# A counting sort of graph edges: the rank of an edge as one maximum over raised counts, and a row table projected with four row buffers and ScalarE copies

## The chip, the cores and the metric

The kernel runs on one core of one Trainium2 chip. The metric is the device time of one execution in microseconds (us). A span is the part of it from the first to the last profiled instruction. TensorE multiplies matrices into PSUM, VectorE, ScalarE and GpSimd work elementwise, SyncE (SP) issues most DMAs.

## The reference, cut to what matters

The model has two layers of graph aggregation, attention-like mixing and a mixture of experts, over 6250 nodes of 256 channels and 200000 edges (src, dst, weight). The change touches only what the first aggregation needs:

```python
xn = layernorm(x)                      # (6250, 256)
x_proj = xn @ W.T                      # the row table
msgs = edge_weight[:, None] * x_proj[src]
out = segment_sum(msgs, dst, num_segments=6250)
```

## The kernel before

`sort_edges_and_table` (line 277) runs first. It sorts the edges by the tile of 125 nodes that holds their src (50 tiles, called bins), writes the projected table to DRAM, and counts whether all edges fit. Behind it a gather stage, two expert stages and their neighbours read the table and the sorted edges; if an edge did not fit, other code sorts again (`scatter_edges` and on).

**The sort.** The edges lie on 128 partitions as 35 groups of 45 columns. A step takes one column of 18 groups (first half, 45 steps) or 17 (second half, 45 steps); these 90 are the main steps. For each group the step finds every edge's rank within its bin and moves the edge to the slot of that rank. Step i is spread over the engines:

- VectorE `build(i)` (line 454): a one-hot of the bin, 128 x 900 bf16 (18 groups x 50 bins), two steps ahead.
- TensorE `before(i)` (line 634): two matmuls with `half_matrix`, ones above the diagonal, add to PSUM banks 0 and 1, for every partition, how many edges of lower partitions fall in each bin. `add(i, rest_matrix)` then adds what lacks to a full column count, so the counts stand ready for the next step.
- VectorE `pick(i)` (line 468): the counts in PSUM times the one-hot. VectorE `rank(i)` (line 474): the sum over the 50 bins, which is the count in the edge's own bin, its rank.
- VectorE `spread(i)` (line 485): compares the rank with a row of numbers (`iota`, in PSUM bank 7), over the window of slots that the column can reach (17 to 109 of 128), and so makes a one-hot of the slot.
- GpSimd (line 407): two products, key and weight times the bin's one-hot, into one of two payload buffers, when the place of two steps ago is done.
- TensorE `place(i)` (line 647): for each group one fp32 matmul (two in the trace) of payload and slot one-hot, into banks 2 to 6.

The order on each engine is written out. VectorE's is pick(i), spread(i-1), rank(i), build(i+2), and in steps 8 to 57 the layer norm statistics of one x tile (line 501). TensorE's is rest(i), when `multiplied` says that pick(i) is done, before(i+1), place(i-1). At the end of a half VectorE keeps the overflow of the counts (line 507) and TensorE clears the banks; ScalarE copies the placed edges out. Ranks of the last 12 columns of a half are kept in `late_ranks`: 24 late steps (lines 523 to 533) place those that overflowed, with bases in PSUM.

**The table.** VectorE computes mean and rstd, normalises row groups 0 and 1 (`rows`, line 536; a group is two tiles, there are 25), then runs checks over the sorted edges (lines 552 to 571). TensorE waits for the sum of these checks (`filled`, line 693), adds it over the partitions (line 695), and only then turns the first group (`turn_rows`, line 697). In the loop of line 572 VectorE copies a group's product from PSUM (line 576) and normalises group g+2 into the buffer that group g left; TensorE turns group g+1 and multiplies group g (line 713); ScalarE copies the turned tiles to SBUF (line 617); SP stores the group's 250 KB, 125 rows of partitions, into the table (line 383), from one of two buffers.

```python
            for g in range(G):                                  # VectorE, line 572
                dve.wait_ge(table_done, g + 1)
                if g > 1:
                    dve.wait_ge(table_out[g % 2], 16 * (g // 2))
                nc.vector.tensor_copy(table_sb[g % 2][0:T, :, :], ps[0:T, 2 + g % 2, :] ...).then_inc(table_ready, 1)
                if g + 2 < G:
                    rows(g + 2)
```

Of the kernel before, what the change touches and what calls it, by code (L numbers as in the profile page):

```python
# [276 lines left out]
def sort_edges_and_table(nc, m, sem, a):  # L277
# [44 lines left out]
        sem("base_out"), sem("slots_out"), sem("slots_turned"), sem("edges_kept"), sem("filled_counted"), sem("filled_summed"))  # L322
    xn_ready, xn_turned, xT_ready, table_done, table_ready, table_out = (
        sem("xn0"), sem("xn0_turned"), sem("xT0"), sem("table0_done"), sem("table0_ready"), [sem(f"table0_out{n}") for n in range(2)])
    xn = [m.work[:, 2 + 2 * n:4 + 2 * n, :] for n in range(2)]
    xT = [m.work[:, 6 + 2 * n:8 + 2 * n, 0:GN] for n in range(2)]
    table_sb = [m.work[:, 10 + 2 * n:12 + 2 * n, :] for n in range(2)]
    X_LOADS = 5 + 5 + 7 + 8
    x_dram = a["x"].rearrange("(t p) d -> p t d", p=T)
    iota = ps[:, 7, 0:P]  # L330
    dst_key = m.dst.bitcast(F32)
    win_key, win_lew = m.win_key[:, 0:WIN_CHUNKS], m.win_lew[:, 0:WIN_CHUNKS, :]
    bases = small[0:1, 240:240 + WG]
# [20 lines left out]
    with nc.Block() as block:  # L354
# [57 lines left out]
        def _(dve):  # L412
# [7 lines left out]
            chain.did(nc.vector.memset(m.win_key[:, WIN_CHUNKS:], 0.0))  # L420
            chain.did(nc.vector.memset(m.win_lew[:, WIN_CHUNKS:, :], 0.0))
            dve.wait_ge(made, 7)
            chain.did(nc.vector.tensor_copy(half_matrix, tri))
            chain.did(nc.vector.tensor_scalar(rest_matrix, tri, -1.0, 1.0, ALU.mult, ALU.add))
            dve.wait_ge(edges_in, 16 * 9)
# [15 lines left out]
            dve.wait_ge(base_taken, 1)  # L441
            dve.wait_ge(prepared, SET_UP)
            dve.wait_ge(iota_out, 1)

            def build(i):

                half, c = steps[i]
                if i > 2:
                    dve.wait_ge(paid, 2 * (i - 2))
                    if i - 3 < MAIN:  # L450
                        dve.wait_ge(all_counted, i - 2)
                    else:
                        dve.wait_ge(multiplied, i - 2)
                nc.vector.tensor_tensor(hots[:, i % 3, :].rearrange("p (g b) -> p g b", b=NT),
                                        by_group(bins)[:, half * HG:(half + 1) * HG, c].unsqueeze(2).to_broadcast([P, HG, NT]),
                                        iota[:, 0:NT].unsqueeze(1).to_broadcast([P, HG, NT]), ALU.is_equal).then_inc(hot_ready, 1)

            def pick(i):

                half, c = steps[i]  # L460
                if i < MAIN:
                    dve.wait_ge(counted, i + 1)
                else:
                    dve.wait_ge(hot_ready, i + 1)
                banks = 0 if i < MAIN else 2 * half
                if i > 1:
                    dve.wait_ge(ranked, i - 1)
                nc.vector.tensor_tensor(products[:, i % 2, :].rearrange("p (a n) -> p a n", a=2), ps[:, banks:banks + 2, 0:HG * NT // 2],
                                        hots[:, i % 3, :].rearrange("p (a n) -> p a n", a=2), ALU.mult).then_inc(multiplied, 1)

            def rank(i):

                dve.wait_ge(multiplied, i + 1)
                nc.vector.tensor_reduce(rank_of(i), products[:, i % 2, :].rearrange("p (g b) -> p g b", b=NT), AX.X, ALU.add).then_inc(ranked, 1)

            def spread(i):

                half, c = steps[i]
                n, (lo, hi) = groups[half], window(i)
                dve.wait_ge(ranked, i + 1)  # L480
                if i >= MAIN:
                    chain.link(nc.vector.tensor_tensor(rank_of(i), rank_of(i), late_ranks[:, half, c - LATE, :], ALU.add))
                if i > 1:
                    dve.wait_ge(placed, i - 1)
                nc.vector.tensor_tensor(slots[:, i % 2, 0:n, 0:hi - lo], iota[:, lo:hi].unsqueeze(1).to_broadcast([P, n, hi - lo]),  # L485
                                        rank_of(i)[:, 0:n].unsqueeze(2).to_broadcast([P, n, hi - lo]), ALU.is_equal).then_inc(slots_ready, 1)

            build(0)
            build(1)
            for i in range(MAIN):  # L490
                pick(i)
                if i:
                    spread(i - 1)
                rank(i)
                if i + 2 < MAIN:
                    build(i + 2)
                t = i - 8
                if t == 0:
# [19 lines left out]
            chain.link(nc.vector.tensor_tensor(over, scan, over, ALU.subtract))  # L518
            nc.vector.tensor_scalar(over, over, -float(P), None, ALU.add).then_inc(based, 1)
            spare = slots[:, 0, :, :].rearrange("p g n -> p (g n)")[:, 0:late_count]  # L520
            chain.link(nc.vector.tensor_scalar(spare, late, float(P), 4096.0, ALU.is_lt, ALU.mult))
            chain.link(nc.vector.tensor_tensor(late, late, spare, ALU.add))
            build(MAIN)
            build(MAIN + 1)
            dve.wait_ge(base_out, 4)
            for i in range(MAIN, len(steps)):
                pick(i)
                if i > MAIN:
                    spread(i - 1)
                rank(i)  # L530
                if i + 2 < len(steps):
                    build(i + 2)
            spread(len(steps) - 1)
# [1 line left out]

            def rows(g):

                if g > 1:
                    dve.wait_ge(xn_turned, g - 1)
                for k in range(2):  # L540
                    normalise(nc, m, xn[g % 2][0:T, k, :], g, k).then_inc(xn_ready, 1)

            dve.wait_ge(turned, BATCHES)
            rows(0)
            rows(1)
            dve.wait_ge(kept, 2 * (BATCHES + 1))
            dve.wait_ge(placed, len(steps))
            spare, count = m.region[:, 0:CHUNKS], small[:, 0:1]
# [20 lines left out]
            chain.did(nc.vector.tensor_scalar(local, node, P - 1, None, ALU.bitwise_and))  # L569
            chain.link(nc.vector.tensor_scalar(m.dst, node, 7, None, ALU.arith_shift_right))  # L570
            chain.link(nc.vector.tensor_copy(m.lew[:, 0:CHUNKS, 0], local))
            for g in range(G):
                dve.wait_ge(table_done, g + 1)
                if g > 1:
                    dve.wait_ge(table_out[g % 2], 16 * (g // 2))
                nc.vector.tensor_copy(table_sb[g % 2][0:T, :, :], ps[0:T, 2 + g % 2, :].rearrange("p (k d) -> p k d", k=2)).then_inc(table_ready, 1)
                if g + 2 < G:
                    rows(g + 2)
            dve.wait_ge(tallied, 1)
            chain.link(nc.vector.tensor_scalar(count, ps[:, 5, 0:1], float(E), None, ALU.is_equal))  # L580
            chain.link(nc.vector.tensor_copy(m.fits[0:1, 0:1], count[0:1, :]))
# [2 lines left out]
        def _(act):  # L584
# [3 lines left out]
            def keep(batch, first, n):  # L588

                act.wait_ge(turned, batch + 1)  # L590
                got = ps[:, spare_bank(batch), 0:n * 2 * NT].rearrange("p (g f b) -> p g f b", f=2, b=NT)
                to_key, to_ew, per, at = (win_key, win_lew[:, :, 1], WG, first) if first < WG else (dst_key, m.lew[:, 0:CHUNKS, 1], CAP, first - WG)
                nc.scalar.copy(to_key.rearrange("p (b c) -> p c b", c=per)[:, at:at + n, :], got[:, :, 0, :]).then_inc(kept, 1)
                nc.scalar.copy(to_ew.rearrange("p (b c) -> p c b", c=per)[:, at:at + n, :], got[:, :, 1, :]).then_inc(kept, 1)

            for half in range(2):
                act.wait_ge(placed, (half + 1) * CW)
# [15 lines left out]
            for g in range(G):  # L613
                act.wait_ge(xn_turned, g + 1)
                if g > 1:
                    act.wait_ge(table_done, g - 1)
                nc.scalar.copy(xT[g % 2], ps[:, g % 2, 0:2 * GN].rearrange("p (h c) -> p h c", h=2)).then_inc(xT_ready, 1)

        @block.tensor
        def _(pe):  # L620
# [41 lines left out]
                clear(bank)  # L662
            before(0)
            for i in range(MAIN):
                pe.wait_ge(multiplied, i + 1)
                add(i, rest_matrix).then_inc(all_counted, 1)
                if i + 1 < MAIN:
                    if (i + 1) % CW == 0:
# [21 lines left out]
            pe.wait_ge(base_taken, 1)  # L690
            pe.wait_ge(kept, 2 * BATCHES)
            nc.tensor.matmul(ps[:, 5, 8:8 + WG], ones[0:1, :], bases, start=True, stop=True).then_inc(base_spread, 1)
            pe.wait_ge(filled, 1)
            pe.wait_ge(kept, 2 * BATCHES + 2)
            nc.tensor.matmul(ps[:, 5, 0:1], ones, small[:, 0:1], start=True, stop=True).then_inc(tallied, 1)

            def turn_rows(g):

                pe.wait_ge(xn_ready, 2 * g + 2)
                if g > 1:  # L700
                    pe.wait_ge(xT_ready, g - 1)
                transpose_group(nc, m, g % 2, xn[g % 2]).then_inc(xn_turned, 1)

            pe.wait_ge(multiplied, len(steps))
            pe.wait_ge(x_in, 16 * X_LOADS)
            turn_rows(0)
            for g in range(G):
# [5 lines left out]
                for k in range(2):  # L713
                    last = rows_times(nc, ps[0:T, 2 + g % 2, k * D:(k + 1) * D], lambda h: xT[g % 2][:, h, k * T:(k + 1) * T],
                                      lambda h: m.w[:, 0, h, :])
                last.then_inc(table_done, 1)


def scatter_edges(nc, m, sem, a):
# [2140 lines left out]
```

## Time and profile before

| | us |
|---|---|
| median of 3 runs (lowest, highest) | 5103.34 (5099.82, 5106.95) |
| the profiled execution | 5104.09 |
| its span | 5102.4 |
| TensorE busy, share of the span | 4615.7 (90%) |
| VectorE busy | 3014.8 (59%) |
| GpSimd busy | 2693.6 (53%) |
| ScalarE busy | 922.4 (18%) |

The profile tells of one execution. A row of a timeline has the start and the length of an operation, its engine (PE is TensorE, PEld its weight load, DVE is VectorE, ACT is ScalarE, POOL is GpSimd), its line, what it writes and reads with shapes, how many were merged (x4), and in brackets the idle time before it with what ended that. PSUM is `ps`, `gather_region` holds the slots and sorted edges, `acc` the one-hots and payload, `work` the row buffers. The granted clock is TensorE's, 1.00 for 2.4 GHz and 0.50 for 1.2. The shares are means over stages of different kinds: the sort and the table end at about 792 us, the rest of the span is the two layers.

### The profile page before, as it was taken

To read this page: it belongs to the slowest core of one execution; us is meant where nothing else is said; L and a number is where in the kernel's file an instruction comes from. 1 tells how busy PE (TensorE), PEld (TensorE's weight loads), DVE (VectorE), ACT (ScalarE), POOL (GpSimd) and SP (SyncE) were. 2 spreads that over 40 slices of the span, in tenths; PEclk is the share of its full clock that TensorE was granted. 3 is DMA by queue.
4 is the path that set the end of the run, shared out by engine and by line. 5 is a ranking of instruction groups with operands and counts; after the bars stand their busy time and mean duration, and the time that the engine had idled before them with its cause. 6 is when DMAs were issued, how large, how long until landed. Compare 5 with 4: busy or idle time off the path is not lost. (4 is left out here: it accounts for less than half of the span.)

```text
span 5102.4 us, 82034 instructions
## 1 busy us (share of the span) xinstructions
PE 4615.7 (90%) x23801; PEld 3976.8 (78%) x23804; DVE 3014.8 (59%) x9491; ACT 922.4 (18%) x1891; POOL 2693.6 (53%) x2741
## 2 busy tenths in 40 slices
PE   7898667899999999999999889999999999999997
PEld 6687656778888888888888777878888888888786
DVE  6979954467677777767777444343434444444442
ACT  0000011112212212221221021222222222222222
POOL 4656513266665666666563465555554555554530
PEclk9969999899999999999999999999999999999998
DMA  3000014133333333333332433333232333333320
GB/s 87 1 1 1 1 39 120 37 112 104 105 102 100 105 101 103 101 102 102 101 106 74 135 103 92 93 91 95 89 96 86 96 88 92 90 93 91 93 71 8
DMA packets 208069, 421.43 MB, mean 83 GB/s; under 512 B 63809, under 2 KB 124385, under 8 KB 207713
## 3 DMA queue, kind: packets, MB, share of 16 engines
q0 software_dynamic: 115200, 314.73, 21.8%
q1 hardware_dynamic: 85169, 77.10, 4.9%
q10 hardware_dynamic: 7344, 26.12, 1.5%
q14 instruction: 286, 2.34, 0.1%
q8 instruction: 70, 1.15, 0.1%
HBM read 372.46 MB, written 45.31 MB: 82 GB/s over the span
## 5 line engine op out<-in xcount | busy, mean ns | idle before, releaser
L1773 POOL DMA_INDIRECT gather_region<-table,idx_stage x2400 | 2296.9, 957 | 1583.8 <-PE ps L1850 717.2
L1850 PE MATMUL ps<-gather_region,acc 128*125 128x257 f32 (+1 forms) x4800 | 1214.6, 397 | 82.8 <-DVE acc L1804 76.8
L1850 PEld LDWEIGHTS ps<-gather_region,acc 128*125 128x125 f32 x4800 | 922.3, 196 | 243.6 <-DVE acc L1804 88.7
L2637 PE MATMUL ps<-work,acc 128*128 128x250 f32 x4000 | 905.7, 375 | 4.4 <-ACT work L2485 4.4
L1804 DVE TENSOR_SCALAR acc<-iota_free,gather_region 128x125 f32<-128x125 f32 x2416 | 678.8, 358 | 306.3 <-PE ps L1850 160.7
L2637 PEld LDWEIGHTS ps<-work,acc 128*128 128x128 f32 x4000 | 747.5, 190 | 87.7 <-ACT work L2485 3.9
L2400 DVE SCALAR_TENSOR_TENSOR x_res<-ps,work,x_res 125x256 f32 (+1 forms) x700 | 303.7, 475 | 638.6 <-PE ps L273 636.3
L2485 ACT ACTIVATE work<-ps,col_bias 128x250 f32<-128x250 f32 x1000 | 414.4, 466 | 1404.0 <-PE ps L2637 1403.5
L273 PE MATMUL ps<-acc,work 128*125 128x256 f32 x2800 | 660.8, 379 | 0.0
L273 PEld LDWEIGHTS ps<-acc,work 128*125 128x125 f32 x2800 | 525.5, 188 | 75.1
L647 PEld LDWEIGHTS ps<-gather_region,acc 128*100 128x100 f32 x3990 | 440.2, 189 | 134.8 <-DVE gather_region L485 127.3
L647 PE MATMUL ps<-gather_region,acc 128*100 128x128 f32 (+35 forms) x3990 | 452.1, 278 | 98.5 <-DVE gather_region L485 98.5
L407 POOL TENSOR_TENSOR acc<-acc 128x900 f32<-128x900 bf16 (+1 forms) x228 | 373.3, 1659 | 293.9 <-PE ps L647 252.6
L1859 PE MATMUL ps<-gather_region 128*125 128x257 f32 (+1 forms) x1600 | 431.0, 393 | 0.0
L1859 PEld LDWEIGHTS ps<-gather_region 128*125 128x125 f32 x1600 | 314.6, 197 | 55.2
L273 PE MATMUL ps<-weights,work 128*125 128x256 f32 x1200 | 300.7, 399 | 24.5 <-DVE work L1096 22.9
L265 PE MATMUL ps<-ident,work 125*128 125x125 f32 x784 | 130.1, 293 | 173.7 <-DVE work L1484 68.9
L273 PEld LDWEIGHTS ps<-weights,work 128*125 128x125 f32 x1200 | 230.2, 199 | 72.6 <-DVE work L1096 27.2
L265 PEld LDWEIGHTS ps<-ident,work 125*128 125x128 f32 x784 | 93.9, 149 | 209.3 <-DVE work L257 79.7
L1786 DVE TENSOR_SCALAR acc<-iota_free,gather_region 128x125 f32<-128x125 f32 x616 | 223.7, 363 | 0.0
L485 DVE TENSOR_TENSOR gather_region<-ps,gather_region 128x2304 f32<-128x2304 f32 (+43 forms) x114 | 205.5, 1803 | 0.8
L1831 PEld LDWEIGHTS ps<-acc 128*128 128x128 f32 x1224 | 187.6, 194 | 20.3 <-ACT gather_region L1877 0.9
(304 smaller groups left out, 3926.6 us busy)
## 6 DMA issues: line engine op xcount, KB each, us to landing
gather_region<-table,idx_stage POOLq DMA_INDIRECT x2400, 2.8
window_blocks<-gather_region SPq DMA_DIRECT2D x102, 250.0 KB, 2.1
gather_region<-window_blocks ACTq DMA_DIRECT2D x51, 500.0 KB, 4.1
table<-work SPq DMA_DIRECT2D x50, 250.0 KB
x_res<-in_x SPq DMA_DIRECT2D x5, 1250.0 KB
acc<-table SPq DMA_DIRECT2D x25, 250.0 KB
out<-x_res SPq DMA_DIRECT2D x25, 250.0 KB
acc<-in_L_ffn_expert_w SPq DMA_DIRECT2D x3, 1536.0 KB
```

Of the source, the lines that this page charges most:

```text
L265: last = nc.tensor.transpose(m.ps[:, bank, h * GN + k * T:h * GN + (k + 1) * T], tiles[0:T, k, h * P:(h + 1) * P], m.ident[0:T, 0:T])
L273: last = nc.tensor.matmul(out, xT(h), w(h), start=start and h == 0, stop=stop and h == KD - 1)
L407: nc.gpsimd.tensor_tensor(pay[:, i % 2, 0:n, f * NT:(f + 1) * NT], hot, by_group(of)[:, first:first + n, c].unsqueeze(2).to_broadcast([P, ...
L647: last = nc.tensor.matmul(ps[0:2 * NT, bank, at + lo:at + hi], pay[:, i % 2, n, :], slots[:, i % 2, n, 0:hi - lo], start=False, stop=False ...
L1773: nc.gpsimd.indirect_dma_start(out=m.long_rows[:, n % LONG, 0:D], out_offset=None, in_=m.table[layer], in_offset=bass.IndirectOffsetOnAxis ...
L1786: nc.vector.tensor_scalar(m.long_hot[:, ring, :], m.iota[:, 0:T], m.win_lew[:, at, 0], m.win_lew[:, at, 1], ALU.is_equal, ALU.mult).then_i ...
L1804: nc.vector.tensor_scalar(m.long_hot[:, slot % RINGS * PRODUCTS + j, :], m.iota[:, 0:T], m.lew[:, at, 0], m.lew[:, at, 1], ALU.is_equal, A ...
L1850: nc.tensor.matmul(m.ps[0:T, 6 + k, 0:width], m.long_hot[:, slot % RINGS * PRODUCTS + j, :], m.long_rows[:, n % LONG, 0:width], start=n % ...
L1859: last = nc.tensor.matmul(m.ps[0:T, 6 + k, 0:width], block, m.window_rows[:, n, 0:width], start=False, stop=False)
L2400: chain.did(nc.vector.scalar_tensor_tensor(to, y[:, k, :], comb[:, k, n:n + 1], to, ALU.mult, ALU.add))
L2485: ins = nc.scalar.activation(to[:, h, :], halves(bank)[:, h, :], func, bias=col(bias + h))
L2637: last = nc.tensor.matmul(ps[:, bank, o * GN:(o + 1) * GN], w[:, at + e, h, o * P:(o + 1) * P], of[:, h, :], start=h == 0, stop=h == 1)
```

## The change

`tri`, the matrix of ones above the diagonal, gets 256 on its diagonal before `half_matrix` and `rest_matrix` are made of it. So the counts hold 256 more in the bin of the edge itself, and the rank plus 256 is the maximum over the 50 bins: pick and rank become one `tensor_reduce` with max, out of PSUM. The slot compare uses numbers raised by 256 (`raised_iota`). Late steps keep pick and sum under new names; their old ranks have 256 taken off in an instruction that was there. TensorE's rest(i) waits for `ranked` instead of `multiplied`.

The table gets four row buffers instead of two, all four filled ahead of the checks; the copy out of PSUM moves from VectorE to ScalarE (`table_rows`, one group behind the turned tiles' copy); TensorE's wait and matmul for the tally move behind its table loop. The stores are as before.

```diff
-    xn = [m.work[:, 2 + 2 * n:4 + 2 * n, :] for n in range(2)]
+    XN = 4
+    xn = [m.work[:, at:at + 2, :] for at in (2, 4, 14, 16)]
...
+            chain.link(nc.vector.scalar_tensor_tensor(tri, m.ident[:, :], RAISE, tri, ALU.mult, ALU.add))
             chain.did(nc.vector.tensor_copy(half_matrix, tri))
...
+            chain.link(nc.vector.tensor_scalar(raised_iota, iota, RAISE, None, ALU.add))
...
+            def rank(i):
+                dve.wait_ge(counted, i + 1)
+                if i > 3:
+                    dve.wait_ge(slots_ready, i - 3)
+                nc.vector.tensor_reduce(rank_of(i).rearrange("p (a g) -> p a g", a=2),
+                                        ps[:, 0:2, 0:HG * NT // 2].rearrange("p a (g b) -> p a g b", b=NT), AX.X, ALU.max).then_inc(ranked, 1)
...
             for i in range(MAIN):
-                pick(i)
+                rank(i)
                 if i:
                     spread(i - 1)
-                rank(i)
...
-            rows(0)
-            rows(1)
+            for g in range(XN):
+                rows(g)
...
-            for g in range(G):
-                dve.wait_ge(table_done, g + 1)
-                if g > 1:
-                    dve.wait_ge(table_out[g % 2], 16 * (g // 2))
-                nc.vector.tensor_copy(table_sb[g % 2][0:T, :, :], ps[0:T, 2 + g % 2, :].rearrange("p (k d) -> p k d", k=2)).then_inc(table_ready, 1)
-                if g + 2 < G:
-                    rows(g + 2)
+            for g in range(XN, G):
+                rows(g)
...
+            def table_rows(g):
+                act.wait_ge(table_done, g + 1)
+                if g > 1:
+                    act.wait_ge(table_out[g % 2], 16 * (g // 2))
+                nc.scalar.copy(table_sb[g % 2][0:T, :, :], ps[0:T, 2 + g % 2, :].rearrange("p (k d) -> p k d", k=2)).then_inc(table_ready, 1)
...
                 nc.scalar.copy(xT[g % 2], ps[:, g % 2, 0:2 * GN].rearrange("p (h c) -> p h c", h=2)).then_inc(xT_ready, 1)
+                if g:
+                    table_rows(g - 1)
+            table_rows(G - 1)
...
-                pe.wait_ge(multiplied, i + 1)
+                pe.wait_ge(ranked, i + 1)
                 add(i, rest_matrix).then_inc(all_counted, 1)
...
-            pe.wait_ge(filled, 1)
-            pe.wait_ge(kept, 2 * BATCHES + 2)
-            nc.tensor.matmul(ps[:, 5, 0:1], ones, small[:, 0:1], start=True, stop=True).then_inc(tallied, 1)
```

The last three lines stand again behind the table's loop on TensorE.

## Rows read from the trace of the kernel before

**Rows 1.** Busy time by stretches: us long, each engine's busy us, granted clock, DMA share, GB/s

```profile
98.00:270.00 172.00, 144.56 (x1367) 122.35 (x1365) 172.00 (x169) 0.00 (x0) 114.22 (x68) 1.00 0.00 1
292.00:370.00 78.00, 78.00 (x426) 69.65 (x425) 46.84 (x53) 0.00 (x0) 35.10 (x22) 0.51 0.00 1
370.00:514.00 144.00, 123.23 (x1170) 104.62 (x1170) 143.50 (x122) 0.00 (x0) 98.26 (x62) 1.00 0.00 1
```

**Rows 2.** The waits from 98 to 270 us: in total, times, longest

```profile
POOL acc L407 <- PE ps L647: 57.6, 34, 2.1
PE ps L647 <- DVE gather_region L485: 27.4, 31, 1.1
```

**Rows 3.** Groups by shape, 98 to 270 us, VectorE: busy us, mean ns, idle before

```profile
L474 DVE TENSOR_REDUCE gather_region<-acc 128x18 f32<-128x900 bf16 x34 | 36.6, 1078 | 0.0
L468 DVE TENSOR_TENSOR acc<-ps,acc 128x900 bf16<-128x900 f32 x34 | 36.6, 1076 | 0.0
```

**Rows 4.** Timeline of VectorE, the picks of steps 10, 17, 44, 57, 58, 88: start, us

```profile
95.21 1.09 DVE L468 TENSOR_TENSOR acc<-ps,acc 128x900 bf16<-128x900 f32 x1 [2.88 <-PE ps L630]
128.42 1.07 DVE L468 TENSOR_TENSOR acc<-ps,acc 128x900 bf16<-128x900 f32 x1
269.29 1.08 DVE L468 TENSOR_TENSOR acc<-ps,acc 128x900 bf16<-128x900 f32 x1
359.71 1.10 DVE L468 TENSOR_TENSOR acc<-ps,acc 128x900 bf16<-128x900 f32 x1 [2.48 <-PE ps L630]
366.81 1.09 DVE L468 TENSOR_TENSOR acc<-ps,acc 128x900 bf16<-128x900 f32 x1 [2.41 <-PE ps L630]
509.98 1.08 DVE L468 TENSOR_TENSOR acc<-ps,acc 128x900 bf16<-128x900 f32 x1
```

**Rows 5.** The line of the scan: duration ns min/median/max, first and last start

```profile
L517 DVE TENSOR_TENSOR_SCAN gather_region<-gather_region,acc x1: 3908/3908/3908, 525.8 to 525.8; 128x1800 f32<-128x1800 f32 x1
```

**Rows 6.** Timeline of TensorE: two adds in a row, twice; one placing and the next adds

```profile
98.66 0.93 PE L630 MATMUL ps<-acc,gather_region 128*128 128x450 bf16 x4
102.56 0.93 PE L630 MATMUL ps<-acc,gather_region 128*128 128x450 bf16 x4
374.52 0.93 PE L630 MATMUL ps<-acc,gather_region 128*128 128x450 bf16 x4
378.26 0.93 PE L630 MATMUL ps<-acc,gather_region 128*128 128x450 bf16 x4
441.03 3.42 PE L647 MATMUL ps<-gather_region,acc 128*100 128x109 f32 x34 [0.84 <-DVE gather_region L485]
444.29 0.93 PE L630 MATMUL ps<-acc,gather_region 128*128 128x450 bf16 x4
```

**Rows 7.** Timeline from the checks to the last copy of the table: start, us, engine

```profile
677.70 1.39 DVE L552 TENSOR_SCALAR_CACHE_REDUCE gather_region<-gather_region 128x1200 f32<-128x1200 f32 x1
687.98 2.99 PE L273 MATMUL ps<-weights,work 128*125 128x256 f32 x8
687.98 0.79 DVE L571 CAST gather_region<-gather_region 128x1200 f32<-128x1200 int32 x1
691.07 0.69 DVE L576 COPY work<-ps 125x512 f32<-125x512 f32 x1 [2.31 <-PE ps L273]
692.46 0.65 PE L265 MATMUL ps<-ident,work 125*128 125x125 f32 x4 [1.50 <-DVE work L257]
692.95 1.89 PE L273 MATMUL ps<-weights,work 128*125 128x256 f32 x8
780.30 0.69 DVE L576 COPY work<-ps 125x512 f32<-125x512 f32 x1 [1.03 <-PE ps L273]
```

**Rows 8.** Groups by shape, 692 to 780 us, ScalarE

```profile
L617 ACT COPY work<-ps 128x500 f32<-128x500 f32 x23 | 13.3, 576 | 75.4 <-PE ps L265 75.4
```

**Rows 9.** Busy time by stretches: a load into 128 partitions, and two stores under way

```profile
70.00:71.00 1.00, 1.00 (x8) 1.00 (x7) 0.00 (x0) 0.00 (x0) 0.00 (x0) 1.00 1.08 260
783.00:784.00 1.00, 0.00 (x0) 0.00 (x0) 0.00 (x0) 0.00 (x0) 0.00 (x0) 1.00 0.34 110
```

More of the change, by code:

```diff
@@ L329, in sort_edges_and_table @@
     x_dram = a["x"].rearrange("(t p) d -> p t d", p=T)
-    iota = ps[:, 7, 0:P]
+    iota, raised_iota = ps[:, 7, 0:P], ps[:, 7, P:2 * P]
+    RAISE = 256.0
     dst_key = m.dst.bitcast(F32)
@@ L452, in build @@
                     else:
-                        dve.wait_ge(multiplied, i - 2)
+                        dve.wait_ge(multiplied, i - 2 - MAIN)
                 nc.vector.tensor_tensor(hots[:, i % 3, :].rearrange("p (g b) -> p g b", b=NT),
@@ L456, in build, with pick_late, rank_late @@
                                         iota[:, 0:NT].unsqueeze(1).to_broadcast([P, HG, NT]), ALU.is_equal).then_inc(hot_ready, 1)
-            def pick(i):
-                half, c = steps[i]
[L461 to L468, printed above, removed]
+            def rank(i):
[4 more added lines that the diff above has]
+                                        ps[:, 0:2, 0:HG * NT // 2].rearrange("p a (g b) -> p a g b", b=NT), AX.X, ALU.max).then_inc(ranked, 1)
+            def pick_late(i):
+                half, c = steps[i]
+                dve.wait_ge(hot_ready, i + 1)
+                dve.wait_ge(ranked, i - 1)
+                nc.vector.tensor_tensor(products[:, i % 2, :].rearrange("p (a n) -> p a n", a=2), ps[:, 2 * half:2 * half + 2, 0:HG * NT // 2],
                                         hots[:, i % 3, :].rearrange("p (a n) -> p a n", a=2), ALU.mult).then_inc(multiplied, 1)
-            def rank(i):
-                dve.wait_ge(multiplied, i + 1)
+            def rank_late(i):
+                dve.wait_ge(multiplied, i + 1 - MAIN)
                 nc.vector.tensor_reduce(rank_of(i), products[:, i % 2, :].rearrange("p (g b) -> p g b", b=NT), AX.X, ALU.add).then_inc(ranked, 1)
@@ L484, in spread @@
                     dve.wait_ge(placed, i - 1)
-                nc.vector.tensor_tensor(slots[:, i % 2, 0:n, 0:hi - lo], iota[:, lo:hi].unsqueeze(1).to_broadcast([P, n, hi - lo]),
+                base = raised_iota if i < MAIN else iota
+                nc.vector.tensor_tensor(slots[:, i % 2, 0:n, 0:hi - lo], base[:, lo:hi].unsqueeze(1).to_broadcast([P, n, hi - lo]),
                                         rank_of(i)[:, 0:n].unsqueeze(2).to_broadcast([P, n, hi - lo]), ALU.is_equal).then_inc(slots_ready, 1)
@@ L520, in _ @@
             spare = slots[:, 0, :, :].rearrange("p g n -> p (g n)")[:, 0:late_count]
-            chain.link(nc.vector.tensor_scalar(spare, late, float(P), 4096.0, ALU.is_lt, ALU.mult))
-            chain.link(nc.vector.tensor_tensor(late, late, spare, ALU.add))
+            chain.link(nc.vector.tensor_scalar(spare, late, P + RAISE, 4096.0, ALU.is_lt, ALU.mult))
+            chain.link(nc.vector.scalar_tensor_tensor(late, late, -RAISE, spare, ALU.add, ALU.add))
             build(MAIN)
@@ L526, in _ @@
             for i in range(MAIN, len(steps)):
-                pick(i)
+                pick_late(i)
                 if i > MAIN:
                     spread(i - 1)
-                rank(i)
+                rank_late(i)
                 if i + 2 < len(steps):
@@ L536, in rows @@
             def rows(g):
-                if g > 1:
-                    dve.wait_ge(xn_turned, g - 1)
+                if g >= XN:
+                    dve.wait_ge(xn_turned, g - XN + 1)
                 for k in range(2):
-                    normalise(nc, m, xn[g % 2][0:T, k, :], g, k).then_inc(xn_ready, 1)
+                    normalise(nc, m, xn[g % XN][0:T, k, :], g, k).then_inc(xn_ready, 1)
             dve.wait_ge(turned, BATCHES)
-            rows(0)
-            rows(1)
+            for g in range(XN):
+                rows(g)
             dve.wait_ge(kept, 2 * (BATCHES + 1))
@@ L571, in _ @@
             chain.link(nc.vector.tensor_copy(m.lew[:, 0:CHUNKS, 0], local))
-            for g in range(G):
-                dve.wait_ge(table_done, g + 1)
-                if g > 1:
-                    dve.wait_ge(table_out[g % 2], 16 * (g // 2))
-                nc.vector.tensor_copy(table_sb[g % 2][0:T, :, :], ps[0:T, 2 + g % 2, :].rearrange("p (k d) -> p k d", k=2)).then_inc(table_ready, 1)
-                if g + 2 < G:
-                    rows(g + 2)
+            for g in range(XN, G):
+                rows(g)
             dve.wait_ge(tallied, 1)
@@ L701, in turn_rows @@
                     pe.wait_ge(xT_ready, g - 1)
-                transpose_group(nc, m, g % 2, xn[g % 2]).then_inc(xn_turned, 1)
-            pe.wait_ge(multiplied, len(steps))
+                transpose_group(nc, m, g % 2, xn[g % XN]).then_inc(xn_turned, 1)
+            pe.wait_ge(ranked, len(steps))
             pe.wait_ge(x_in, 16 * X_LOADS)
@@ L716, in _ @@
                 last.then_inc(table_done, 1)
+            pe.wait_ge(filled, 1)
+            pe.wait_ge(kept, 2 * BATCHES + 2)
+            nc.tensor.matmul(ps[:, 5, 0:1], ones, small[:, 0:1], start=True, stop=True).then_inc(tallied, 1)
 def scatter_edges(nc, m, sem, a):
```

## The prediction

> **What bounds the kernel now.** The change lies in the first stage, which sorts the edges and projects the row table; all behind it only starts earlier. I read the busy time by stretches first. The sort's main loop has 90 steps in two halves of 45 (18 groups of edges, then 17). From 98 to 270 us and from 370 to 514 us VectorE is busy all the time at a granted clock of 1.00 and TensorE is not; from 292 to 370 us it is the other way round, TensorE 78.00 of 78.00 us at a clock of 0.51 [rows 1]. The reader is to see two regimes: a fast one that VectorE bounds, a slow one that TensorE bounds. The waits say the same: in the first fast stretch TensorE idles 27.4 us in 31 waits, all for the slot compare of line 485 [rows 2].
>
> The groups by shape give VectorE's step: pick and rank at 1.08 us each, one as the other (operations overlap a little, so each sets the next back by 1.00 us) [rows 3]; a build of the same size, the slot compare and, while there are any, the statistics of one x tile make up the rest. The times of the picks give the pace. In the first half steps 10 to 16 take 33.2 us, steps 17 to 43 140.9 us. At the slow clock a step takes 7.10 us, and VectorE waits 2.41 us in each; from step 58 on, 30 steps take 143.2 us [rows 4].
>
> **The main loop.** The pick (counts times one-hot, 900 elements out of PSUM) and the sum of its products become one maximum over PSUM. Nothing else leaves VectorE's step.
>
> *The price of the new reduction.* The trace has no reduction that reads PSUM. From below: the present sum over 900 elements takes 1.08 us from SBUF, and the pick takes as much though it reads PSUM [rows 3]. From above: the dearest operation by element is the scan, 3.91 us for 1800, so 1.95 for 900 [rows 5], which would eat the gain whole. I take 1.08, the row of the same operation and element count, and so VectorE's step is shorter by one operation's pace, 1.00 us.
>
> *What is late next.* TensorE's step is four adds and 36 (second half 34) placing matmuls. Where nothing holds it, it takes 102.56 - 98.66 = 3.90 us in the first half at 60 columns and 378.26 - 374.52 = 3.74 us in the second; at the widest, 109 columns, the placing of the second half takes 444.29 - 441.03 = 3.26 us and with 0.77 us of adds 4.03 [rows 6]; the first half, with two matmuls more, some 4.2. So the new step is the larger of TensorE's and VectorE's less 1.00:
> - steps 10 to 16: VectorE 33.2/7 - 1.00 = 3.74, TensorE 3.97 (between 3.90 and 4.2, narrow end). 33.2 - 7 x 3.97 = 5.4 us saved.
> - steps 17 to 43: VectorE 140.9/27 - 1.00 = 4.22 on the mean, up to 4.44 where TensorE needs 4.2. Full gain, 27.0 us.
> - steps 58 to 87 (no statistics left): VectorE 3.77, TensorE between 3.74 and 4.03, so 3.89. 143.2 - 30 x 3.89 = 26.5; less 1 us for the first of them, still partly slow: 25.5.
> - the ends of the halves, where the rank stands in the chain to the counts' evacuation: 2 x 1.00 us.
>
> Sum 59.9 us; I take 59. The slow steps save nothing: VectorE already waits 2.41 us there. GpSimd's payload products wait 57.6 us in 34 steps for the placing [rows 2], 1.7 us a step; a step shorter by 1.0 leaves them 0.7.
>
> *Waits.* The adds of the rest matrix now wait for the rank instead of the pick; both are the first operation of VectorE's step, so the wait does not move. Behind it stand the next counts, which the next rank needs one slot compare and one build later, over 2 us. The late 24 steps keep their operations. Scaling the diagonal falls into the wait for the edges; the raised iota (128 elements, under 0.3 us) delays the first build, but the first adds come behind seven clears on TensorE, which end later. Both zero; without that cover, 0.5 us.
>
> **The table.** Now a group is a ring: VectorE copies a product out, normalises two tiles into a buffer, TensorE turns them, ScalarE copies, TensorE multiplies. From the first copy, 691.07, to the 25th, 780.30, a group takes 3.72 us; turning and multiplying take 692.46 to 694.84, 2.4 us with the drain, some 2.2 in a row [rows 7]. The change opens the ring: four buffers, the product's copy on ScalarE, the tally's matmul at the end.
>
> - *Start.* TensorE now multiplies its first group only at 687.98, behind the tally, which waits for VectorE's checks. The first two of the four tile operations that end at 677.70 would let it start at 677.2, and do three groups until some 685. The fifth group's tiles come after VectorE's block of checks, 677.70 to 688.77 [rows 7], which two more pairs of tiles push back by 1.3 us: 690.1, tiles at 690.8. So TensorE idles nearly 6 us. After the idle time of now the eight multiplies of the first group took 2.99 us, not 1.89 [rows 7]: I charge the fourth group 3.8 us, to 694.6.
> - *Pace.* 21 groups remain. TensorE 2.2 us. ScalarE 0.58 [rows 8] for the turned tiles and as much for the product (512 columns against 500), 1.2 us. VectorE 0.7. The store: with two in flight it moved 110 GB/s at a DMA share of 0.34 [rows 9], so 256 kB take 2.3 us. I take 2.3 us: 48.3 us, last copy at about 743, 37 us earlier. If the waits of store, ScalarE and TensorE don't mesh, 2.8 us and 27 saved; if all hide, 40.
>
> The store's 0.34 could be a moment's load or a cap. The Trainium skill (DMA: Bandwidth & Descriptors, "Why a DMA increments its semaphore by 16 and not by 1") says that a transfer uses the largest number of engines up to 16 that divides its slowest dimension; 125 rows would give 5 of 16, 0.31, and the trace agrees: a load into 128 partitions ran at 1.08 and 260 GB/s [rows 9]. By it the pace can't go under 2.3; without it the sum would be 2 us better.
>
> [...]
>
> The stores are still issued by SP, which waits for the copies alone. Behind the tally now at the end stand two small VectorE operations, which the last store's landing covers.
>
> **Sum.** 59 + 37 = 96 us. The profiled execution took 5104.1 us (span 5102.4), the median of the runs shown is 5103.3: 5104.1 - 96 = 5008.
>
> **Rivals.**
> - *TensorE stays slow for longer, the one that ends slower.* The slow clock began behind the narrow steps at the start of a half and ended at about step 10 in one and step 58 (the 13th) in the other, with TensorE busy throughout [rows 1, 4]; nothing shows why there. Each further slow step costs 7.1 less 3.9, 3.2 us. Against 96 us that decides from 30 of the 64 fast steps on: the second half slow to its end gives 5104, both halves 5008 + 64 x 3.2 = 5213. Against: the new step only makes TensorE denser, and the slow steps stay as they are. Slower 3%, no change 2%.
> - *The clock rises sooner* for the same reason, five steps in each half: 5008 - 32 = 4976. 8%.
> - *The reduction out of PSUM costs two passes*, 1.95 us: the loop gains nothing, 5104 - 37 = 5067. For: no row shows it; against: the pick reads PSUM at full pace. 5%.
> - *The loops don't mesh*: TensorE and VectorE, within 5% of each other, each wait a little for the other, 0.3 us in each of 64 steps, and the table runs at 2.8 us: 5008 + 19 + 10 = 5037. 17%.
> - *The ranks come out wrong.* Then the count of kept edges fails, and the fallback sorts again on another path; at the price of the present sort (677 us) over 5680. The raise of 256 exceeds every count of a bin (5760 edges over 50 bins), so 1%.
>
> **How the numbers follow.** The forecast has 64%. Its range: the meshing rival above (5037), 4990 below (all table waits hidden, three slow steps fewer per half, 3 + 19). To hold 8 in 10 I take 4985 to 5045. A measurement of this kernel can tell 0.2%, some 10 us, from no change: faster is everything but the first and the last rival, 0.94; same 0.02; slower 0.04.
>
> **What would show it.** Right: the picks' line gone, a reduction from PSUM of 128x900 at 1.08 us, VectorE steps of 4.0 to 4.4 us between 98 and 240 us, TensorE near full there, its waits for line 485 nearly gone; the late steps start about 58 us earlier; table copies on ScalarE 2.3 us apart with a gap of some 6 us behind the third multiply. Wrong: a reduction of 1.9 us; slow steps beyond the 15th of a half; table copies over 2.8 us apart; a shift at 792 us that the end of the span does not keep.

## The result, and the profile after

The changed kernel takes 4973.71 us (median of 4, 4963.8 to 4987.34) against 5101.72 before: ratio 0.9753, 95% interval 0.9730 to 0.9776. The forecast was 5008, its lower end 4985: the sign was right, but the gain is 34 us larger than forecast and the time lies below the range. The profiled execution took 4963.8 us (span 4962.1), 140.3 less than that of before. Two marks divide this: normalising starts at 602.2 us instead of 676.4 (74.2 of it), the first gather behind the table at 685.5 instead of 793.2 (33.5 more), and from there to the end it is 4276.6 us instead of 4309.2: 32.6 more, where I had said that nothing changes.

Busy time of the changed kernel by stretches (columns as in [rows 1]):

```profile
98.00:270.00 172.00, 165.93 (x1553) 145.22 (x1551) 158.85 (x158) 2.32 (x5) 130.26 (x78) 0.96 0.01 1
292.00:370.00 78.00, 78.00 (x705) 70.81 (x705) 66.66 (x60) 0.00 (x0) 58.94 (x37) 0.89 0.01 1
370.00:440.00 70.00, 70.00 (x697) 63.00 (x696) 68.93 (x55) 0.00 (x0) 58.35 (x38) 1.00 0.00 1
```

TensorE and VectorE are now both nearly full in the fast stretches, and the clock is up for most of 292 to 370 us, where it was 0.51 [rows 1]. The waits from 98 to 240 us (total us, times, longest):

```profile
POOL acc L409 <- PE ps L659: 28.0, 35, 1.6
PE ps L659 <- DVE gather_region L493: 0.3, 2, 0.2
```

VectorE's group of the new reduction in the same stretch (columns as in [rows 3]):

```profile
L467 DVE TENSOR_REDUCE gather_region<-ps 128x18 f32<-128x900 f32 x34 | 36.4, 1071 | 0.6 <-PE ps L642 0.6
```

Over about the same steps, 10 to 43, TensorE's 27.4 us of waits for the slot compare [rows 2] are 0.3, and the maximum out of PSUM costs 1.07 us, as the sum had done [rows 3]. The starts of this reduction in steps 10, 44, 55 to 58 and 88, on VectorE's timeline:

```profile
94.31 1.09 DVE L467 TENSOR_REDUCE gather_region<-ps 128x18 f32<-128x900 f32 x1 [3.88 <-PE ps L642]
...
236.21 1.07 DVE L467 TENSOR_REDUCE gather_region<-ps 128x18 f32<-128x900 f32 x1
...
308.38 1.09 DVE L467 TENSOR_REDUCE gather_region<-ps 128x18 f32<-128x900 f32 x1 [3.60 <-PE ps L642]
312.89 1.10 DVE L467 TENSOR_REDUCE gather_region<-ps 128x18 f32<-128x900 f32 x1 [0.95 <-PE ps L642]
316.81 1.08 DVE L467 TENSOR_REDUCE gather_region<-ps 128x18 f32<-128x900 f32 x1
320.54 1.08 DVE L467 TENSOR_REDUCE gather_region<-ps 128x18 f32<-128x900 f32 x1
...
434.57 1.08 DVE L467 TENSOR_REDUCE gather_region<-ps 128x18 f32<-128x900 f32 x1
```

Steps 10 to 43 take 141.9 us (before 174.1), 58 to 87 114.0 (143.2), 3.80 each [rows 4]. Steps 55 to 57 take 4.5, 3.9 and 3.7 instead of 7.1: here the clock rose three steps sooner.

The table, on ScalarE's timeline: copies 1 to 4 and the last of 25:

```profile
606.37 0.58 ACT L603 COPY work<-ps 125x512 f32<-125x512 f32 x1 [1.50 <-PE ps L273]
...
608.52 0.58 ACT L603 COPY work<-ps 125x512 f32<-125x512 f32 x1 [1.09 <-PE ps L273]
...
611.30 0.58 ACT L603 COPY work<-ps 125x512 f32<-125x512 f32 x1 [1.72 <-DMA table<-work]
...
620.92 0.58 ACT L603 COPY work<-ps 125x512 f32<-125x512 f32 x1 [2.57 <-PE ps L273]
...
672.88 0.58 ACT L603 COPY work<-ps 125x512 f32<-125x512 f32 x1 [1.52 <-DMA table<-work]
```

TensorE's timeline between copies 3 and 4:

```profile
616.65 1.10 PE L265 MATMUL ps<-ident,work 125*128 125x125 f32 x4 [6.00 <-DVE work L257]
617.54 3.35 PE L273 MATMUL ps<-weights,work 128*125 128x256 f32 x8
```

The copy takes 0.58 us as taken from [rows 8]; the gap is there with TensorE's 6.00 us and a slow multiply of 3.35; from copy 4 to copy 25 a group takes 51.96/21 = 2.47 us, forecast 2.3. ScalarE's waits from 604 to 685 us say why:

```profile
ACT work L603 <- DMA table<-work: 30.7, 21, 3.1
```

Busy time in a stretch of the stores:

```profile
650.00:651.00 1.00, 1.00 (x7) 0.89 (x6) 0.74 (x2) 0.00 (x0) 0.00 (x0) 1.00 0.34 115
```

### The profile page after: what moved, and what is told of

Its sections match the earlier page's. It is cut to its first block and busy times, and to the rows that moved or that the text cites. A ratio compares the mean times of both kernels' runs of the same rounds, so it can differ in the third digit from the quotient of the medians.

```text
span 4962.1 us, 81947 instructions
## 1 busy us (share of the span) xinstructions
PE 4567.0 (92%) x23804; PEld 3952.4 (80%) x23804; DVE 2915.2 (59%) x9378; ACT 934.9 (19%) x1916; POOL 2695.3 (54%) x2741
## 5 line engine op out<-in xcount | busy, mean ns | idle before, releaser
L659 PE MATMUL ps<-gather_region,acc 128*100 128x128 f32 (+35 forms) x3990 | 438.1, 273 | 49.7 <-DVE gather_region L493 48.8
L265 PEld LDWEIGHTS ps<-ident,work 125*128 125x128 f32 x784 | 92.4, 145 | 160.1 <-DVE work L1496 63.1
```

The source lines that it names most:

```text
L265: last = nc.tensor.transpose(m.ps[:, bank, h * GN + k * T:h * GN + (k + 1) * T], tiles[0:T, k, h * P:(h + 1) * P], m.ident[0:T, 0:T])
L659: last = nc.tensor.matmul(ps[0:2 * NT, bank, at + lo:at + hi], pay[:, i % 2, n, :], slots[:, i % 2, n, 0:hi - lo], start=False, stop=False ...
```

## The experiments

Three questions: what shortened the rest of the span, to which no line of the change belongs; what paces the table; what sets the seven-microsecond steps. For the first there were three theories, in this order. *Clock:* TensorE spends less time at half clock, and that time falls by chance in each execution; half of what is saved of it is saved in all. *Inheritance:* the first stage leaves something behind (clock, queues) that makes the rest faster. *Place*, formed behind the first four runs: VectorE's code ahead of the layers is 136 instructions shorter (1070 recorded ahead of the first gather, now 934), so the loops behind it lie elsewhere in the pieces in which instructions are fetched. The numbers of all runs (layer 0: from the first gather to the 1105th; layer 1: from the 1251st to the end; last column: instruction packets, of 8 KB each, of queue q14 in layer 1; stages in us from the profiled execution):

| kernel | time, us | ratio (95%) | VectorE instr. ahead of gathers, and modulo 128 | normalising | first gather | layer 0 | layer 1 | packets |
|---|---|---|---|---|---|---|---|---|
| before | 5101.72 | | 1070, 46 | 676.4 | 793.2 | 1816 | 2186 | 126 |
| before again | 5102.42 | 0.9995 (0.9986-1.0005) | 1070, 46 | 669.3 | 786.9 | 1816 | 2193 | 125 |
| after | 4973.71 | 0.9753 (0.9730-0.9776) | 934, 38 | 602.2 | 685.5 | 1820 | 2149 | 127 |
| after again | 4972.55 | 0.9736 (0.9720-0.9752) | 934, 38 | 601.7 | 684.1 | 1822 | 2157 | 127 |
| rank alone | 4886.93 | 0.9574 (0.9553-0.9595) | 982, 86 | 620.3 | 737.3 | 1780 | 2067 | 14 |
| table alone | 4953.33 | 0.9705 (0.9689-0.9721) | 1024, 0 | 670.7 | 753.0 | 1780 | 2113 | 126 |
| after + 48 | 4846.68 | 0.9500 (0.9485-0.9516) | 982, 86 | 605.2 | 686.9 | 1784 | 2062 | 15 |
| before + 40 | 4954.49 | 0.9714 (0.9698-0.9730) | 1112, 88 | 680.9 | 799.0 | 1778 | 2070 | 15 |
| after + 128 | 4971.91 | 0.9743 (0.9726-0.9759) | 1062, 38 | 608.4 | 690.0 | 1824 | 2154 | 127 |
| after + 80 | 5004.37 | 0.9789 (0.9771-0.9807) | 1014, 118 | 602.2 | 684.6 | 1859 | 2149 | 126 |
| wide windows | 4939.28 | 0.9683 (0.9667-0.9699) | 934, 38 | 575.7 | 657.0 | 1824 | 2151 | 126 |
| split stores | 4969.04 | 0.9734 (0.9714-0.9754) | 934, 38 | 601.9 | 676.2 | 1824 | 2154 | 127 |
| checks dealt out | 4989.94 | 0.9766 (0.9749-0.9783) | 942, 46 | 610.9 | 686.5 | 1815 | 2183 | 126 |
| all together | 4809.05 | 0.9409 (0.9393-0.9425) | 992, 96 | 557.5 | 623.8 | 1811 | 2069 | 18 |

**Both kernels again**, unchanged but for a blank line.

> The kernel before, once more. In the first profiles the first stage (to the first gather) took 793 us before and 686 after, the rest 4309 and 4277. Theory, clock: the 33 us of the rest and some 12 us of the first stage are half of the time that TensorE spent at half clock less, and this falls differently in every execution; so here the first stage takes 793 within 12 us, the rest may be anywhere from 4275 to 4312, and half of its half-clock time explains the difference within 5 us. Rival, inheritance: the rest is faster because of something the change leaves behind; then the rest takes 4309 within 3 us here, whatever the clock record shows.

> The changed kernel, once more. Theory, clock: first stage 686 within 15 us, the rest anywhere from 4275 to 4312, its difference to 4277 within 5 us of half the difference in half-clock time; total 4960 to 4990. Rival, inheritance: the rest takes 4277 within 3 us again, total 4963 within 15.

Both totals repeat. Behind the first gather they take 4316 and 4288 us. The first lies above what either theory allowed. The second fits the clock theory (11.6 us more than in the first execution of the changed kernel; its half-clock time there, worked out from the granted clock, is 28.7 us more, half of which is 14.4) and lies outside the 3 us of inheritance. Before's second execution also left the 7.1 us steps three steps sooner (start of step 58: 359.3 us instead of 366.8), so that shift comes without the change.

**Each part alone.** Rank alone undoes the table's part:

```diff
-    XN = 4
-    xn = [m.work[:, at:at + 2, :] for at in (2, 4, 14, 16)]
+    xn = [m.work[:, 2 + 2 * n:4 + 2 * n, :] for n in range(2)]
...
+                nc.vector.tensor_copy(table_sb[g % 2][0:T, :, :], ps[0:T, 2 + g % 2, :] ...).then_inc(table_ready, 1)
```

Table alone undoes the rank's:

```diff
-                rank(i)
+                pick(i)
                 if i:
                     spread(i - 1)
+                rank(i)
...
```

> The rank change alone, with the table loop of before. Theory: the main loop saves 60 us where the slow steps stay as many as before, and 3.2 us more for each slow step less; so the table starts 60 to 75 us earlier, the first stage takes 718 to 733 us, table copies stay 3.80 us apart, and the rest takes 4275 to 4312 with its half-clock time. Rival, inheritance: the rest is at 4277 here if it is the rank that leaves something behind, at 4309 if not.

> The table change alone, with pick and sum of before. Theory: the sort takes 676 us within 10 to the first normalised tile, the table's stage is 33 us shorter, copies 2.4 us apart with one gap near 10 us; the first stage takes 760 us within 12; the rest 4275 to 4312 with its half-clock time. Rival, inheritance: the rest is at 4277 here if it is the table that leaves something behind, at 4309 if not.

In the first stage each part does its own share: rank alone brings normalising forward by 56.1 us and leaves the 117 us from there to the first gather; table alone shortens these from 116.8 to 82.3. Rank alone's first stage, 737, ended 4 us behind its range, as its clock rose later; table alone's, 753, is in its range. But the totals don't add: the half beats the whole by 86 us (4972.55 - 4886.93), because layer 1 runs in 2067 us with 14 packets of instructions instead of 2149 with 127, and layer 0 in 1780 instead of 1820. Behind the first gather the two take 4150 and 4197 us, below the ranges of both theories, and half of the half-clock time that they save against the changed kernel, some 34 us in each, is far from the 127 and 79 us that they gain. Table alone makes the same rows and leaves the same stage behind as the whole; that speaks for place.

**The place alone.** Empty VectorE instructions (an increment of a semaphore that nobody waits for) in front of the sort:

```diff
+            for _ in range(48):
+                chain.apart()
             dve.wait_ge(edges_in, 16 * 9)
```

48 and 128 (later 80) in the changed kernel, 40 in the one before.

> The changed kernel with 48 semaphore increments that nobody waits for put into VectorE's program, in its idle time before the edges land; so VectorE has as many instructions ahead of the layers' loops as in the rank change alone (982), the work is the same. Theory, place of the code: the loops of the two layers fetch VectorE's instructions again in every turn or not by where the loop lies in 8 KB pieces (128 instructions of 64 bytes), and VectorE waits for that. Then the fetches of queue q14 in the second layer vanish as in the rank change alone, the rest takes 4150 us within 15 and the total 4837 within 20. Rival, inheritance from the work (ScalarE's copies, the table's end): the rest stays at 4277 to 4288, the total at 4972 within 15.

> The kernel before with 40 such increments, 1110 instructions ahead, which lie in an 8 KB piece as the 982 do (both leave 86 of 128). Theory, place of the code: the first stage stays at 790 within 12 us, the rest falls from 4309 to 4150 within 15, the total to 4940 within 20, with nothing of the change in it. Rival, inheritance: 5103 within 10.

> The changed kernel with 128 increments, one whole piece of 8 KB. Theory, place of the code in 8 KB pieces: nothing moves, the rest takes 4277 to 4290, the total 4972 within 15. Rival: the number of instructions ahead counts in another way (as such, or modulo another size); then the rest leaves this range, down to 4150 or up to 4320.

48 instructions that do nothing make the changed kernel 127 us faster, 40 make the one before 147 us faster, and 128 change nothing. The first gather stays within 6 us. All three came out as the theory of the place had them. Inheritance has fallen. Where the time goes can be read from the DMA queues between 3300 and 4500 us, first of the changed kernel (packets, MB, share):

```profile
q0 software_dynamic: 32659, 89.22, 25.8%
q10 hardware_dynamic: 4065, 14.47, 3.4%
q1 hardware_dynamic: 7140, 7.17, 1.9%
q14 instruction: 71, 0.58, 0.2%
```

The same stretch of the one with 48 more, where these are all the queues:

```profile
q0 software_dynamic: 34094, 93.15, 26.8%
q10 hardware_dynamic: 4320, 15.36, 3.8%
q1 hardware_dynamic: 7650, 7.68, 2.1%
```

71 packets in 14 turns of the loop, five a turn; in the other kernel none, and it moves more data in the same time. VectorE's timeline at the start of a turn in the changed kernel:

```profile
3990.45 0.06 DVE L2423 MEMSET small<- 1x1 f32 x1
3994.96 1.12 DVE L1816 TENSOR_SCALAR acc<-iota_free,gather_region 128x125 f32<-128x125 f32 x4 [4.45 <-issue]
```

And in the one with 48 more:

```profile
4069.65 0.06 DVE L2425 MEMSET small<- 1x1 f32 x1
4070.35 1.11 DVE L1818 TENSOR_SCALAR acc<-iota_free,gather_region 128x125 f32<-128x125 f32 x4 [0.64 <-issue]
```

The engine waits 4.45 us for nothing but its next instruction. Of the instruction queues, between 3990.5 and 3995 us, there is one packet:

```profile
q14 instruction: 1, 0.01, 0.4%
```

Waits of the whole of layer 1 in the changed kernel:

```profile
DVE acc L1816 <- issue: 106.5, 66, 4.6
...
PE ps L265 <- DVE work L1496: 53.1, 24, 6.2
```

With 48 more:

```profile
DVE acc L1818 <- issue: 18.5, 46, 0.7
...
PE ps L265 <- DVE work L1498: 7.1, 2, 6.2
```

VectorE loses 88 us, TensorE waits 46 us for it. Two more of TensorE's waits for VectorE shrink too: 18.2 to 2.2 us for the one-hots of line 1816, 7.1 to 0.3 for line 2414. Busy time of layer 1 (columns as in [rows 1]) in the kernel before:

```profile
2916.90:5102.40 2185.50, 2036.18 (x9328) 1737.69 (x9326) 923.50 (x3507) 490.40 (x1082) 1107.71 (x1197) 0.96 0.30 87
```

In the changed kernel:

```profile
2813.20:4962.10 2148.90, 2008.69 (x9326) 1720.18 (x9324) 920.54 (x3507) 490.46 (x1082) 1111.16 (x1197) 0.97 0.30 88
```

With 48 more:

```profile
2775.10:4836.80 2061.70, 1990.59 (x9326) 1715.06 (x9324) 919.40 (x3507) 490.44 (x1082) 1112.85 (x1197) 0.98 0.31 91
```

Between the last two TensorE idles 69.1 us less, which the three waits make up (46 + 16 + 7), and is busy 18.1 us less with as many matmuls, at a higher granted clock: together the 87 us. Between the first two it is the clock above all, 27.5 us of busy time and 9.1 us idle. So the clock theory had found where much of the 33 us lies, but it is not chance: the half-clock time behind the first gather, worked out from the granted clock, goes with the place too, 305, 309 and 307 us in the three runs with remainder 46, 249 to 281 in the five with 38, 177 to 183 in the four with 86, 88 and 0. Why a place leaves more of it was not traced. A turn takes 85.4 us (VectorE's line 1502 from 4023.03 to 4108.41) against 81.2 (line 1504, 4017.39 to 4098.59).

**Wide windows.** A slot window of at least 88 columns, so that no placing product is narrow.

```diff
-        return max(0, int(low)), min(P, int(high) + 1)
+        low, high = max(0, int(low)), min(P, int(high) + 1)
+        low = max(0, min(low, P - 88))
+        return low, max(high, low + 88)
```

> The changed kernel with every window of slots at least 88 columns wide (the added columns compare and place zeros); the number of instructions is the same everywhere. Theory: the slow steps of TensorE go with the narrow placing at the start of a half; steps 2 to 9 and 47 to 55 then take 4.0 to 4.4 us at a granted clock of 1.00 instead of 7.1 to 7.4, the first stage becomes 45 us shorter within 15, the total 4925 within 20. Rival: the slow stretch comes from the idle time ahead of it and ends by itself some time later; then steps stay at 7 us for 50 to 60 us, and the total stays at 4972 within 15.

The stretch from 292 to 370 us:

```profile
292.00:370.00 78.00, 78.00 (x774) 70.26 (x772) 78.00 (x63) 0.00 (x0) 64.44 (x42) 1.00 0.01 2
```

The granted clock is 1.00 and the steps that took 7.0 to 7.4 us take 3.93 to 3.97, so the slow steps go with the narrow placing, as expected; the first stage, expected 45 us shorter within 15, is 28.5 us shorter than in the first execution of the changed kernel. Against the kernel with 128 more, measured beside it, it gains 33 us; nearly 20 more are lost in step 8, which now comes before the input has landed (waits from 55 to 100 us):

```profile
DVE gather_region L510 <- DMA col_bias<-in_L_ffn_router_b: 19.0, 1, 19.0
```

**The table's pace.** Each store in two:

```diff
-                sp.dma_start(to[:, 2 * g:2 * g + 2, :], table_sb[g % 2][0:T, :, :]).then_inc(table_out[g % 2], 16)
+                for lo, hi in ((0, 112), (112, T)):
+                    sp.dma_start(to[lo:hi, 2 * g:2 * g + 2, :], table_sb[g % 2][lo:hi, :, :]).then_inc(table_out[g % 2], 16)
...
```

> The changed kernel with each table store issued as two, of rows 0 to 111 and 112 to 124 (the same bytes, 25 more issues on SyncE, VectorE untouched). Theory: the store of 125 rows is what paces the table copies now (the DMA engines' share is 0.34 at 115 GB/s while it runs, and ScalarE's copies wait 30.7 us for stores in 21 waits), so with the split the share rises, those waits go, the copies follow each other about 2.2 us apart instead of 2.42, and the first gather comes 5 us earlier (2 either way): about 4968 in all, hardly to be told from 4973. Rival: something else paces the table (multiplication and copy in turn), the copies stay 2.4 apart and nothing moves.

Busy time in a stretch of the stores:

```profile
650.00:651.00 1.00, 1.00 (x7) 0.84 (x7) 0.00 (x0) 0.10 (x1) 0.00 (x0) 1.00 0.79 213
```

ScalarE's waits at the copies from 604 to 676 us:

```profile
ACT work L604 <- PE ps L273: 26.3, 23, 2.6
...
ACT work L604 <- DMA table<-work: 2.9, 2, 1.7
```

The share rises from 0.34 to 0.79, the waits for stores fall from 30.7 us to 2.9, TensorE paces the copies, and the first gather comes 9.3 us earlier (normalising to gather 74.3 instead of 83.3), more than the 3 to 7 expected. So the stores paced the table; the total moves less than its runs scatter.

**Checks dealt out**, one behind each group of tiles from the fifth on:

```diff
+            check = checks()
             for g in range(XN, G):
                 rows(g)
+                next(check, None)
...
```

> The changed kernel with the checks of the node numbers dealt out, one of them behind each group of tiles from the fifth on, instead of all in one block behind the fourth (the same instructions in another order). Theory: the block is why TensorE stands 6 us for VectorE's normalised rows behind the third group and ScalarE's copies have one gap of 9.62 us, so this gap goes and the first gather comes 7 us earlier (2 either way): about 4966 in all. Rival: VectorE is then late a little at every group, or the stores pace the table so that the time comes back behind it, and the first gather stays within 2 us.

ScalarE's third and fourth copies:

```profile
620.05 0.59 ACT L628 COPY work<-ps 125x512 f32<-125x512 f32 x1 [1.70 <-DMA table<-work]
...
622.17 0.58 ACT L628 COPY work<-ps 125x512 f32<-125x512 f32 x1 [1.05 <-DMA table<-work]
```

The gap of 9.62 us is 2.12, and normalising to gather takes 75.6 us instead of 83.3, the 7 expected. But the first gather, at 686.5, comes no earlier, because the sort's clock rose two steps later here (some 9 us), and the whole is 16 us slower than the changed kernel, 24 more than expected: the edit added 8 recorded VectorE instructions, which puts the loops at 46 of 128, where those of before lie, and layer 1 takes what it takes there (2183; before 2186 and 2193). I had not counted the instructions.

**All together**, with 48 empty instructions and the statistics six steps later, and **80 empty instructions** alone:

```diff
-                t = i - 8
+                t = i - 14
...
```

> The changed kernel with four edits together: 48 empty VectorE instructions in front of the sort (as in the run that made the changed kernel 4847), windows of at least 88 columns, both edits of the table (split stores, checks dealt out), and the statistics of the input rows six steps later, so that no step waits for their load. Theory, by adding: the first stage gives 33 (wide windows) + 19 (the step that waited for the load) + 5 + 7, so about 4847 - 64 = 4783, 4775 to 4800. Rival: the stages share their gains (a faster sort meets a load that is no faster, or a table paced by its stores), and no more than the 33 comes, 4814 or above.

> The changed kernel with 80 empty VectorE instructions in front of the sort, 32 more than in the run that reached 4847. Theory: what counts is where VectorE's loop of the second layer lies in pieces of 8 KB (128 instructions), and a loop that fits at 48 must stop fitting somewhere on the way to 128, where the time is again 4972: between 4847 and 4972 here, with the first gather at 688 and packets of instructions in the second layer's loop if the time is above 4870 and none if it is below. Rival: the empty instructions themselves help by their number: then not above 4847.

All together is the fastest, 0.9409 of before, but 4809 misses the 4775 to 4800 expected. The first stage gives 63.1 us against the kernel with 48 more (686.9 to 623.8; by adding, 64), so nothing is shared. But layer 0 gives 27 back and layer 1 7: the count is 992, not 982, eight of it from the checks, and the loops lie ten places on. For 80 the rival falls (48 help, 80 harm), but so does my bracket: layer 1 is back at 2149 with all its packets, and layer 0, which I had taken for nearly fixed, is at 1859 the slowest of all. The issue waits of line 1818 in layer 1 are 20.8 us here, hardly more than the 18.5 with 48, though layer 1 is 87 us longer: a wait at a turn's start (5.93 us, before 4038.85) is there put down to TensorE, though two packets of q14 start in it.

## Why the prediction was wrong, and where it was right

**The step that failed** is the sentence "all behind it only starts earlier". The first stage became 108 us shorter in the profiled execution, inside the range (58 to 118 below before); the other 33 us came from layer 1, 37 less, and layer 0, 4 more. In layer 1 27.5 us of it are TensorE's busy time at a higher granted clock. These follow from the place of VectorE's loops: eight rows of the table have remainder 38 or 46, with layer 1 times that go by the remainder and not by which of the two kernels computes (2149 to 2157, and 2183 to 2193), and empty instructions alone move either kernel to 2062 to 2070. At nearly equal places (before + 40 at 88, after + 48 at 86) the change is worth 4954.49 - 4846.68 = 108 us. The sign "a shift at 792 us that the end of the span does not keep" came true, on the side of a gain that the text had not priced.

**The main loop** was priced nearly right. Steps 10 to 43 gained 32.2 us, forecast 32.4; steps 58 to 87 29.2, forecast 25.5, because I took them as TensorE's 3.89 and they run at 3.80. The second half's clock rose three steps sooner, some 9 us; that is a part of what the rival "the clock rises sooner" says, but not for its reason, as the kernel before does the same in another execution. Against that execution (normalising at 669.3) the sort gained 67, forecast 59. As a whole the first stage gained 108 us instead of 96: 15 more in the sort, 9 of them that shift, and 3.5 less in the table.

**The table** gained 33.5 us, forecast 37. Start, gap and slow fourth multiply came as written; the term mis-sized is the pace, 2.47 instead of 2.3, 3.6 us over 21 groups. The stores' 0.34 [rows 9] was a cap and not a moment's load, as the split shows; by the Trainium skill (DMA: Bandwidth & Descriptors, "Why a DMA increments its semaphore by 16 and not by 1") 125 rows use 5 engines and 112 rows 16, and the trace agrees, 0.34 and 0.79.

**The rivals.** No slow step beyond the 15th of a half, no two-pass reduction, and the loops mesh (TensorE's waits 0.3 us).

## What to carry to other kernels

An edit that changes the number of instructions ahead of a long loop can move that loop's time by more than the edit itself; look at the instruction queue's packets inside the loop before and after, and at "issue" waits (with 80 more the packets showed it and these waits did not), and compare edits at equal places, by padding. Judge a change by the stretches that it touches, and a part by its own run: here the half beat the whole for a reason that lies in the work of neither. When a store paces a loop, look at the DMA share: a low one under load may come from the number of rows.

## What was not expected of the hardware

VectorE's instructions come in packets of 8 KB, and a loop of layer 1 (330 recorded VectorE instructions a turn) fetches five of them in every turn or none. Across the 14 runs both layers' times go with the count ahead modulo 128: remainders 86 to 96 give layer 1 2062 to 2070 us, 0 gives 2113, 38 gives 2149 to 2157, 118 2149, 46 2183 to 2193; layer 0 (476 a turn, packets in all kernels) takes 1778 to 1784 at 0, 86 and 88, 1815 to 1824 at 38 and 46, but 1811 at 96 and 1859 at 118.

The Trainium skill (Runtime: NRT & Kernel Launch, "Instruction fetch mechanics") says that a taken branch to a target outside the buffer stalls for a fetch, that the buffer holds 512 instructions and that blocks have 256. The stalls at the turn's start agree. The blocks don't: 128 more leave the time as it was, and the packets have 8 KB. That a loop which touches four pieces of 128 stays and one that touches five is fetched anew would fit the five packets; this is argued, not shown, as are the times at 0 and 118. The recorded 330 instructions by themselves can touch four pieces at most, so the loop would have to hold more instructions than the trace records, which no run shows.
